# A mixing product in 64-column halves, and norms applied in one operation

### What does this kernel compute?

```python
def _L1_cond_ref(Efou, y, weight):          # Efou: x (64, 64, 256); y: cond (64, 256)
    b, img_size, in_f = Efou.shape
    scale = 1.0 / math.sqrt(in_f)
    w = scale * weight[:, :, :, 0] * y[:, None, :]
    dnorm = jax.lax.rsqrt(jnp.sum(w * w, axis=2, keepdims=True) + 1e-08)
    w = w * dnorm                            # one norm for each sequence and output feature
    E = Efou.reshape(b, in_f, img_size)
    x = jnp.einsum('boi,bil->bol', w, E)
    return x.reshape(b, img_size, out_f)
...
    h = jax.nn.relu(jnp.einsum('bsd,fd->bsf', x, Wq1) + b1)    # 256 -> 1024, Wq1 in -1, 0, 1
    out = jnp.einsum('bsf,df->bsd', h, Wq2) + b2               # 1024 -> 256
...
x = x + _L1_ffn_ref(_L1_cond_ref(x, cond_1024, ...), ...)
```

### Which lines change?

The mixing product of a tile gave a PSUM tile with the two sequences (64 rows each) on the two halves of the partitions and 256 output positions in columns; `normalise` moved four 64x128 blocks of it to their transposed places, multiplying each by norms. Now each of the 6 products is written as four, with 64 columns of weights (one sequence) and 128 moving columns each, and the output half h goes to PSUM partitions 64h to 64h+63. The PSUM tile then has the layout of the result, and `normalise` is one 128x256 operation. The norms in DRAM are stored half by half, so that a load for one half of the partitions is again one run of 256 numbers.

```diff
@@ -92,7 +92,7 @@
 
     y_d = dram("cond_experts_out", (2 * N + SLOT_TILES * P, D))
     z_d = dram("ffn_experts_out", (2 * N + SLOT_TILES * P, D))
-    norm_d = dram("norms", (BATCH, D))
+    norm_d = dram("norms", (2, BATCH, P))
     x1_d = dram("residual", (N, D))
 
     root = ExitStack()
@@ -1069,7 +1069,8 @@
                         sp.dma_start(Wr_f[:], Wr).then_inc(wr_in, 16)
                         sp.wait_ge(w_in, 16 * 6)
                         sp.wait_ge(nrm_done, 1)
-                        sp.dma_start(norm_d, nrm[:]).then_inc(nrm_out, 16)
+                        sp.dma_start(norm_d.rearrange("h b j -> b h j"),
+                                     nrm[:].rearrange("b (h j) -> b h j", h=2)).then_inc(nrm_out, 16)
 
                         def load(c):
                             sp.wait_ge(co_done, free(c.t))
@@ -1274,9 +1275,9 @@
                                 for d, s in ((z0, z_d[bass.ds(c.t * P, P), :]), (z1, z_d[bass.ds(c.t * P + N, P), :]),
                                              (xr, x[bass.ds(c.t * P, P), :])):
                                     sp.dma_start(d[:, c.slot], by_position(s)).then_inc(z_in[c.slot], 16)
-                                for bb in range(2):
-                                    sp.dma_start(norm[bb * SEQ:(bb + 1) * SEQ, c.slot, :],
-                                                 norm_d[bass.ds(c.t * 2 + bb, 1), :].rearrange("o d -> (o d)")
+                                for h in range(2):
+                                    sp.dma_start(norm[h * SEQ:(h + 1) * SEQ, c.slot, :],
+                                                 norm_d[h, bass.ds(c.t * 2, 2), :].rearrange("b j -> (b j)")
                                                  .partition_broadcast(SEQ)).then_inc(z_in[c.slot], 16)
 
                         def keep(c):
@@ -1335,10 +1336,15 @@
                             pe.wait_ge(e_xmlo, ready(c.t))
                             pe.wait_ge(e_zf, free(c.t))
 
-                            for ql in range(2):
-                                MM(mix_ps[b], xm_hi[:, b, ql, :], WT_hi[:, ql, :], start=(ql == 0), stop=False)
-                                MM(mix_ps[b], xm_hi[:, b, ql, :], WT_lo[:, ql, :], start=False, stop=False)
-                                last = MM(mix_ps[b], xm_lo[:, b, ql, :], WT_hi[:, ql, :], start=False, stop=(ql == 1))
+                            for bb in range(2):
+                                rows, place = slice(bb * SEQ, (bb + 1) * SEQ), slice(bb * P, (bb + 1) * P)
+                                for ql in range(2):
+                                    for xs, ws in ((xm_hi, WT_hi), (xm_hi, WT_lo), (xm_lo, WT_hi)):
+                                        for h in range(2):
+                                            last = MM(mix_ps[b][h * SEQ:(h + 1) * SEQ, place], xs[:, b, ql, rows],
+                                                      ws[:, ql, h * P:(h + 1) * P],
+                                                      start=(ql == 0 and ws is WT_hi and xs is xm_hi),
+                                                      stop=(ql == 1 and xs is xm_lo))
                             last.then_inc(e_mix, 1)
 
                         def up(c):
@@ -1466,13 +1472,10 @@
                             dve.wait_ge(e_mix, ready(c.t))
                             dve.wait_ge(e_zhi, free(c.t))
 
-                            for bb in range(2):
-                                for h in range(2):
-                                    rows, cols = slice(bb * SEQ, (bb + 1) * SEQ), slice(h * P, (h + 1) * P)
-                                    last = TT(zf[h * SEQ:(h + 1) * SEQ, b, :, rows],
-                                              mix_ps[b][rows, cols].rearrange("p (k t) -> p k t", k=KC),
-                                              norm[rows, c.slot, cols].rearrange("p (k t) -> p k t", k=KC), ALU.mult)
-                            last.then_inc(e_zf, 1)
+                            TT(zf[:, b].rearrange("p k (b t) -> p b k t", b=2),
+                               mix_ps[b].rearrange("p (b k t) -> p b k t", b=2, k=KC),
+                               norm[:, c.slot, :].rearrange("p (b k t) -> p b k t", b=2, k=KC),
+                               ALU.mult).then_inc(e_zf, 1)
 
                         def mixed_lo(c):
                             b, pr = c.slot % 2, c.slot // 2
```

### Where does the old version spend its time?

How to read it: one execution, slowest core, us unless ns; L and a number is a source line. 1 busy time by engine, 2 the same in 40 slices (tenths; PEclk the granted TensorE clock), 3 DMA queues, 4 the chain that set the end, 5 groups by cost and what they waited for, 6 DMA issues and landing times. The chain is left out here.

```text
span 926.5 us, 22004 instructions
## 1 busy us (share of the span) xinstructions
PE 718.0 (77%) x5348; PEld 531.4 (57%) x5349; DVE 626.8 (68%) x1455; ACT 383.6 (41%) x917; POOL 445.5 (48%) x468
## 2 busy tenths in 40 slices
PE   4598999928999994243045999999999637887888
PEld 1245656626777773132033777777777526776776
DVE  2787778824566663568875777777777438898895
ACT  4543344313454552343101322233322128777775
POOL 0027777712444443347753555656566344444440
PEclk9799999958999997555556999999999959999999
DMA  7985665546344442895001222222222145656662
GB/s 259 399 308 194 214 249 201 200 155 226 125 132 129 130 130 69 250 288 185 6 0 46 76 80 84 79 79 79 79 80 81 55 143 153 179 177 180 177 184 80
DMA packets 102128, 137.56 MB, mean 148 GB/s; under 512 B 13968, under 2 KB 85456, under 8 KB 100176
## 3 DMA queue, kind: packets, MB, share of 16 engines
q1 hardware_dynamic: 85520, 89.64, 30.0%
q0 software_dynamic: 16000, 45.11, 14.5%
q10 hardware_dynamic: 576, 2.43, 0.7%
HBM read 83.57 MB, written 53.54 MB: 148 GB/s over the span
## 5 line engine op out<-in xcount | busy, mean ns | idle before, releaser
L390 POOL DMA_INDIRECT cond_experts_out<-cond_yo,cond_si x72 | 69.8, 970 | 94.3 <-DVE cond_yo L563 92.6
L381 POOL DMA_INDIRECT ffn_xg<-cond_out,ffn_gi x72 | 69.8, 969 | 78.4 <-DVE ffn_gi L523 74.8
L735 POOL DMA_INDIRECT cond_slots_in<-xrow,row_idx x64 | 71.2, 1113 | 36.0 <-POOL row_idx L730 26.2
L390 POOL DMA_INDIRECT ffn_experts_out<-ffn_yo,ffn_si x72 | 71.2, 989 | 32.8 <-issue 19.5
L502 ACT ACTIVATE ffn_hb_hi<-bank 128x512 f16<-128x512 f32 x72 | 43.0, 597 | 95.2 <-PE bank L463 84.4
L475 PE MATMUL bank<-W2f_hi,ffn_hb_hi 128*128 x288 | 78.5, 273 | 0.5 <-DVE ffn_yo L560 0.5
L477 PE MATMUL bank<-W2f_lo,ffn_hb_hi 128*128 x288 | 78.5, 273 | 0.0
L476 PE MATMUL bank<-W2f_hi,ffn_hb_lo 128*128 x288 | 78.5, 273 | 0.0
L1364 PE MATMUL bank<-V_q,u_hi 128*128 128x256 f16 x256 | 57.7, 273 | 24.7 <-DVE u_lo L1489 24.7
L490 ACT ACTIVATE ffn_xb_hi<-bank 128x256 f16<-128x256 f32 x72 | 27.6, 384 | 118.8 <-PE bank L441 118.8
L540 DVE TENSOR_TENSOR ffn_hs<-bank,b_all 128x512 f32<-128x512 f32 x72 | 49.8, 691 | 38.3 <-PE bank L455 38.3
(11 more groups left out here) (249 smaller groups left out, 2289.4 us busy)
## 6 DMA issues: line engine op xcount, KB each, us to landing
stage<-in_wexp SPq DMA_DIRECT2D x8, 1536.0 KB, 6.6
cond_slots_in<-ys SPq DMA_DIRECT2D x18, 512.0 KB, 9.8
cond_xg<-cond_slots_in SPq DMA_DIRECT2D x72, 128.0 KB, 2.1
y<-cond_experts_out POOLq DMA_DIRECT2D x32, 256.0 KB, 4.4
z<-ffn_experts_out SPq DMA_DIRECT2D x64, 128.0 KB, 2.3
hidden<-in_xT SPq DMA_DIRECT2D x8, 512.0 KB, 5.9
xrow<-in_x SPq DMA_DIRECT2D x32, 128.0 KB, 2.4
shared_out<-ys SPq DMA_DIRECT2D x32, 128.0 KB, 1.7
```

Source lines behind the costliest of these rows:

```text
L381: pool.indirect_dma_start(out=xg[:, c.slot, :], out_offset=None, in_=src, in_offset=bass.IndirectOffsetOnAxis(ap=gi[:, c.slot, :], axis=0) ...
L390: pool.indirect_dma_start(out=dst, out_offset=bass.IndirectOffsetOnAxis(ap=si[:, c.slot, :], axis=0), in_=yo[:, c.slot, :], in_offset=None ...
L735: pool.indirect_dma_start(out=xs_d, out_offset=bass.IndirectOffsetOnAxis(ap=row_idx[:, u, k:k + 1], axis=0), in_=xrow[:, u, :], in_offset= ...
```

### What were the times without the change?

| | before |
|---|---|
| time, median of 3 runs | 931.71 us (927.93 to 933.97) |
| profiled execution: its time / its span | 928.2 us / 926.5 us |
| TensorE matmuls: busy, share of the span | 718.0 us, 77% |
| VectorE: busy, share | 626.8 us, 68% |
| ScalarE: busy, share | 383.6 us, 41% |
| GpSimd: busy, share | 445.5 us, 48% |

### What did the forecast say?

A ring across VectorE and TensorE was taken to bound the last stage: -1.46 + 0.66 = -0.80 us a pair, 16 pairs, -13 us, cut to -11 us by ScalarE's wait for norms. Predicted 921 us, 80% within 912 to 946.

### Faster or slower?

About level: a run takes 0.37% less time than it did.

| | before | after |
|---|---|---|
| time, median of 17 runs each | 930.36 us (927.06 to 936.52) | 926.88 us (926.15 to 929.44) |
| ratio of after to before, 95% interval | | 0.9963 [0.9948, 0.9978] |
| profiled execution, span | 926.5 us | 925.3 us |
| VectorE busy | 626.8 us | 613.1 us |
| TensorE matmuls busy | 718.0 us | 724.2 us |

What follows compares the result with a forecast made beforehand.

Steps and rivals of the forecast that it cites:

- the rival with bare weight loads: Last stage, mixing product: weight loads bare between matmuls, 2.5 us mixing, TensorE 6.0 us a tile, about 957 us.
- a ring across VectorE and TensorE: Last stage: normalise, u_lo, down product and next mixing product wait on each other, setting 5.15 us a tile.
- the ring would give -0.40 us a tile, -13 us over 32 tiles: Last stage: -1.46 us normalising, +0.66 us for one mixing product, makes -0.80 us a pair, 16 pairs, -13 us.
- gives some of it back: ScalarE's first term waiting for norms, 40.7 us, a second loop with fewer normalises: turns -13 us into -11 us.

### Why was the prediction wrong?

The main cause: SyncE's issuing of DMAs held the last stage, before the change and after it, so time saved on VectorE became waiting. Each tile of 128 tokens has eight DMA issues on SyncE's queue; with the gaps between them they take 5.12 us (20.49 us for four tiles, 824.51 to 845.00 us, in the profile after). From 780 to 900 us that queue waited for other engines 3.4 us before and 1.5 us after, and from the 10th tile's load to the last one's a tile took 5.13 us before and 5.12 us after. One more issue of 0.5 KB a tile made the changed kernel 17.6 us slower (944.47 us). With both norm loads left out from the fifth tile on, two issues and 128 KB a tile less, the change was worth 7.7 us (924.05 to 916.38 us) in place of 3.5.

Point by point:

- That VectorE would save 0.73 us a tile was right: four operations of 288 ns became one of 418 ns.
- That the mixing product would cost 0.66 us a tile more was too high. It takes 0.89 us after (821.11 to 822.00 us, from the end of the slot of the last down matmul) where six slots of 0.11 us were 0.66: +0.23 us. The 24 matmuls with weight loads hidden, one after the other, were the model; the trace shows them two at a time. A weight load of 64 columns is recorded with 115 ns, not the estimated 50, and is hidden all the same, so the rival with bare weight loads did not come about.
- That a ring across VectorE and TensorE set the pace at 5.15 us a tile is the step that failed. The ring was VectorE's norms, then its low hidden parts (u_lo), TensorE's down product that waits for them, the mixing product queued behind that, and the norms of a next tile. It was inferred from two engines that were not saturated and wait for each other; SyncE's queue was not counted. Without the norm loads the old kernel needed 4.80 us a tile (317 matmuls in 40 us), and there SyncE's queue waited 27.3 us of 120 for VectorE's norms, which it hardly did before (2.3 us). So the ring could turn about 0.3 us a tile faster than it did, and a saving in it was worth little until SyncE's string got shorter.
- That the ring would give -0.40 us a tile, -13 us over 32 tiles, was not tested in the kernel as it is. With the norm loads left out the change took 0.38 us off each tile in 40 us of the stage, but that agreement is luck: the mixing product had been priced 0.43 us a pair too high, and what stopped the gain was TensorE's own work (32 matmuls of 0.11 us and 0.89 us of mixing, 4.41 us, for a tile of 4.42), not the ring. Nor did all 32 tiles gain: of the 7.8 us between the two profiled spans, 7.5 lie between the 10th tile's load and the last one's (106.5 us without the change, 99.0 with it).
- That ScalarE's wait for the norms "gives some of it back", priced at 2 us, was the right row with the wrong weight. The 40.7 us of that wait, in 160 us, were read as a second loop with fewer of VectorE's norms in it. They were the mark of a queue that hardly ever rests, and the price was 4.2 us between the 7.7 us without the loads and the 3.5 us with them.

Where the saved time went can be read in the profile after. VectorE's wait before the low part of the mixed result (zT_lo) grew from 11.3 to 25.1 us (740 to 900 us), because ScalarE, which makes the high part (zT_hi), still waited 39.7 us for the norms. And u_lo grew from 759 to 980 ns, 12.6 us in all, without being the limit: with the one issue more it took 993 ns, and the issue still cost its full price, 0.64 us a tile. With the norm loads left out the same code took 764 ns.

The new mixing product was not what capped the gain. With one operation for the norms on the old mixing product the kernel took 925.07 us, against 926.88 us with both parts. What stays open is why the new mixing product with the four norm operations was as slow as 938.44 us.

### What carries over to other kernels?

Before a saving on one engine is priced, count a tile's DMA issues on the queue that makes them, with the gaps: if the string is as long as the tile and that queue's own waits are nearly nil, suspect it as the floor, though no busy share shows it, and test it with one small issue more. Two engines that wait for each other below saturation are no proof that their loop sets the pace; look for a wait that comes from outside it, such as one for a DMA. Here the next step to try would be fewer or moved issues on SyncE, in a form that does not slow the transfers; no run here did that.

### What did the runs show of the hardware?

**Two half-width matmuls at a time.** The timeline of TensorE after, around a mixing product:

```profile
821.00 0.27 PE L1371 MATMUL bank<-V_q,u_lo 128*128 128x256 f16 x1
821.21 0.25 PE L1344 MATMUL bank<-WT_hi,xm_hi 128*64 128x128 f16 x2
821.28 0.22 PE L1344 MATMUL bank<-WT_lo,xm_hi 128*64 128x128 f16 x2
821.34 0.22 PE L1344 MATMUL bank<-WT_hi,xm_lo 128*64 128x128 f16 x2
...
821.84 0.22 PE L1344 MATMUL bank<-WT_hi,xm_lo 128*64 128x128 f16 x2
822.00 0.28 PE L1359 MATMUL bank<-zT_hi,V_q 128*128 128x256 f16 x1
```

Each row is the pair for the two halves of the PSUM partitions, and the next pair follows after 0.055 us, half of the 0.11 us of a 256-column matmul: a pair of 128 columns takes together what 128 columns of a full-width matmul take. The extra time is at the edges: from start to start it is 0.21 us into the product, where two like matmuls are 0.11 us apart, and 0.16 us out of it, where two pairs are 0.055 us apart, so about 0.1 us at each. The Trainium skill, TensorEngine Tiling (Array Packing), section Tiling Modes, Key Properties, says that tiles execute in parallel and that a change of tiling mode drains TensorE; this case's trace agrees with the first by the 0.055 us, and the edges of 0.21 and 0.16 us fit the second.

**VectorE beside GpSimd.** Two u_lo operations took 1.96 us (822.84 to 824.80 us) while GpSimd ran beside them from 822.25 to 823.17 and from 823.52 to 824.24 us, and 1.34 us in the run without the norm loads, where the overlap was 0.20 us (GpSimd 823.29 to 823.97, VectorE from 823.77 us). In the kernel before, two of them took 1.62 us with 0.47 us of overlap (from 823.65 us) and 1.29 us with none (from 839.80 us). The Trainium skill, SBUF — State Buffer, section SBUF: two separate sides, has a VectorE operation with two SBUF inputs and a GpSimd operation that reads SBUF exclude each other at a shared port pair. The trace agrees in direction, the more overlap the longer; no run here isolates it.

**One DMA that slows the others.** Two norm loads of 64 partitions, written as one with a leading dimension of 2 at its source, left the bytes as they were, but three kinds of other transfers took 4.7 to 5.5 us to land in place of 2.3 to 2.6, and the kernel was 28.6 us slower (955.44 us). The Trainium skill, DMA: Bandwidth & Descriptors, section Why a DMA increments its semaphore by 16 and not by 1, says that a DMA runs on the largest number of engines, up to 16, that divides the slowest dimension of both sides, which is 2 here. The landings fit that; no run here shows the engines one by one.
